# Two-layer attention and expert kernel: layer 0's experts weighted per token behind their last product, in place of weights spread by TensorE

### What does this kernel compute?

```python
xn = _layernorm(x)
x = x + _L0_attn_ref(xn, ...) + _L0_ffn_ref(xn, ...)
# _L0_ffn_ref, 8 experts, 128 wide:
weights = _routing_weights(x, Wr, temperature)      # one weight per token and expert
gate = jnp.einsum('btd,edi->beti', x, Wg)
up = jnp.einsum('btd,edi->beti', x, Wu)
h = jax.nn.silu(gate) * up
e_out = jnp.einsum('beti,eid->betd', h, Wd)
out = jnp.einsum('bte,betd->btd', weights, e_out)
# layer 1: xn = _layernorm(x); causal attention of 16 heads of 8, and experts picked by argmax
```

### What does the change do?

The product that spreads an expert's weights, the turn of the weights and their split into three bf16 parts are gone. `down0` now writes a bank of its own, from `glc` without the weight. VectorE then, for each of four token tiles, multiplies that bank by the token's weight (a value for each partition) and adds it to `x`, which holds the residual. The heads' products alone are in `ysum`, and are added to `x` before the last expert is.

```diff
 def expert(b, e):
     add(b, ("gate", e), "glu_a", e + 1)
     add(b, ("up", e), "glu_b", e + 1)
-    add(b, ("wb", e), "glu_c", e + 1)
+def down(b, e):
+    add(b, ("down", e), "weighted", NT * (e + 1))
...
# TensorE
-def turn_weights(up, claim): ...
 def expert0(e):
...
-    o = claim(("wb", e))
-    pe.wait_ge(sem["wT_copied"], up("wT_copied", 1))
-    pe.matmul(o, selw[:, e, :], wT[:, :], start=True, stop=True).then_inc(sem["wb_made"], 1)
 def down0(e):
-    pe.wait_ge(sem["glu_c"], up("glu_c", e + 1))
-    if e == 0 and b:
-        pe.wait_ge(sem["out_ready"], up("out_ready", 0))
-    add_product(glc[:, e % 2, :], wd[:, e, :], e == 0, e == NE - 1).then_inc(sem["down0_added"], 1)
+    o = claim(("down", e))
+    pe.wait_ge(sem["glu_b"], up("glu_b", e + 1))
+    for t in range(NT):
+        mm = pe.matmul(o[:, P * t:P * (t + 1)], glc[:, e % 2, P * t:P * (t + 1)], wd[:, e, :], start=True, stop=True)
+    mm.then_inc(sem["down0_made"], 1)
...
# VectorE
-def route_parts(up):
+def route_scale(up):
     step(up, "route0", dve.tensor_scalar(R[12], R[11], 0.5, None, ALU.mult))
-    step(up, "route0", dve.tensor_copy(wp[:, :, 0:NE], R[12]))
-    step(up, "route0", dve.tensor_tensor(R[13], R[12], wp[:, :, 0:NE], ALU.subtract))
-    step(up, "route0", dve.tensor_copy(wp[:, :, NE:2 * NE], R[13]))
-    step(up, "route0", dve.tensor_tensor(wp[:, :, 2 * NE:3 * NE], R[13], wp[:, :, NE:2 * NE], ALU.subtract))
-def copy_weights(b): ...
 def glu_fn(e):
...
-    dve.tensor_tensor(glu[:, :], glu[:, :], bank(b, ("up", e)), ALU.mult).then_inc(sem["glu_b"], 1)
-    dve.wait_ge(sem["glu_b"], up("glu_b", e + 1))
     if e >= 2:
-        dve.wait_ge(sem["down0_added"], up("down0_added", e - 1))
-    dve.wait_ge(sem["wb_made"], up("wb_made", e + 1))
-    dve.tensor_tensor(glc[:, e % 2, :], glu[:, :], bank(b, ("wb", e)), ALU.mult).then_inc(sem["glu_c"], 1)
+        dve.wait_ge(sem["down0_made"], up("down0_made", e - 1))
+    dve.tensor_tensor(glc[:, e % 2, :], glu[:, :], bank(b, ("up", e)), ALU.mult).then_inc(sem["glu_b"], 1)
+def weighted(e):
+    dve.wait_ge(sem["down0_made"], up("down0_made", e + 1))
+    if e == 0:
+        dve.wait_ge(sem["residual_loaded"], up("residual_loaded", 16))
+        dve.wait_ge(sem["route0"], up("route0", PER["route0"]))
+    if e == NE - 1:
+        dve.wait_ge(sem["heads_added"], up("heads_added", 1))
+    for t in range(NT):
+        if e:
+            dve.wait_ge(sem["weighted"], up("weighted", NT * (e - 1) + t + 1))
+        dve.scalar_tensor_tensor(x[:, t, :], bank(b, ("down", e))[:, P * t:P * (t + 1)], R[12][:, t, e:e + 1], x[:, t, :],
+                                 ALU.mult, ALU.add).then_inc(sem["weighted"], 1)
...
 for a in range(2):
+    if a:
+        weighted(3)
     glu_fn(4 * a)
     glu_fn(4 * a + 1)
...     # reciprocals of den
+    weighted(4 * a)
...
+    glu_fn(4 * a + 2)
     if a and more:
         split_h(up_next)
-    glu_fn(4 * a + 2)
+    weighted(4 * a + 1)
     normalize0(a, 0)
...
     glu_fn(4 * a + 3)
-dve.wait_ge(sem["down0_added"], up("down0_added", NE))
-dve.wait_ge(sem["residual_loaded"], up("residual_loaded", 16))
-dve.tensor_tensor(x1[:, :, :], x[:, :, :], ysum.rearrange("p (t d) -> p t d", t=NT), ALU.add)\
-    .then_inc(sem["x1_ready"], 1)
-dve.wait_ge(sem["x1_ready"], up("x1_ready", 1))
-moments(up, 1, x1)
+    weighted(4 * a + 2)
+dve.wait_ge(sem["out0_added"], up("out0_added", 2 * CH))
+dve.wait_ge(sem["weighted"], up("weighted", NT * (NE - 1)))
+dve.tensor_tensor(x[:, :, :], x[:, :, :], ysum.rearrange("p (t d) -> p t d", t=NT), ALU.add)\
+    .then_inc(sem["heads_added"], 1)
+weighted(NE - 1)
+moments(up, 1, x1, lambda t: dve.wait_ge(sem["weighted"], up("weighted", NT * (NE - 1) + t + 1)))
```

More of the change, by code:

```diff
@@ L70 @@
     "xT_made": 1, "hT_made": 1, "xT_copied": 1, "hT_copied": 1, "h_splits": 3, "x_splits": 2,
-    "z_made": 1, "route0": 37, "route_tanh": 1, "route_exp": 2, "wT_made": 1, "wT_copied": 1,
+    "z_made": 1, "route0": 33, "route_tanh": 1, "route_exp": 2,
     "v_made": 8, "v_copied": 8, "q_made": 16, "q_copied": 16, "q16_made": 16,
@@ L75 @@
     "den_made": 4, "rden_made": 4, "pv_half": 8, "spread_made": 8, "spread_copied": 8, "pv_made": 8, "oT_made": 8,
-    "out0_added": 8, "wb_made": 8, "gate_made": 8, "up_made": 8, "tanh_made": 8,
-    "glu_a": 8, "glu_b": 8, "glu_c": 8, "down0_added": 8,
-    "x1_ready": 1,
+    "out0_added": 8, "heads_added": 1, "weighted": NE * NT, "gate_made": 8, "up_made": 8, "tanh_made": 8,
+    "glu_a": 8, "glu_b": 8, "down0_made": 8,
     "stats1": 4, "moments1": 4, "biased1": 1, "scales1": 1, "xn1_ready": 4, "x1T_made": 1, "x1T_copied": 1, "splits1": 2,
@@ L176, in claims @@
                 add(b + 1, "hT", "hT_copied", 1)
-            if a == 0 and b == 0:
-                add(0, "wT", "wT_copied", 1)
             expert(b, 4 * a)
@@ L182, in claims @@
                 add(b, ("den", a, w), "rden_made", 2 * a + w + 1)
+            down(b, 4 * a)
             if a == 0:
@@ L190, in claims @@
                 spread_jobs(b, a)
+            down(b, 4 * a + 1)
             pv_jobs(b, a)
@@ L194, in claims @@
             expert(b, 4 * a + 3)
+            down(b, 4 * a + 2)
             if a == 0:
                 v_jobs(b, 1, range(NT))
-        if more:
-            q_jobs(b + 1, 0, range(Q_FIRST))
+            elif more:
+                q_jobs(b + 1, 0, range(Q_FIRST))
+            down(b, 4 * a + 3)
         if more:
@@ L243, in claims @@
             v_jobs(b + 1, 0, range(1, NT))
-            add(b + 1, "wT", "wT_copied", 1)
         else:
@@ L377, in build @@
         rw = sb("rw", [P, 12, NT], F32)
-        wpx = sb("wpx", [P, 24 * (NT - 1) + P], BF16)
-        wp = wpx[:, 0:24 * NT].rearrange("p (t n) -> p t n", t=NT)
-        wT = sb("wT", [P, S], BF16)
         mx = sb("mx", [P, 4, NT, HH], F32)
@@ L634, in route_product @@
                 mm.then_inc(sem["z_made"], 1)
-            def turn_weights(up, claim):
-                turn(claim("wT"), lambda t: wpx[:, 24 * t:24 * t + P], lambda t: pe.wait_ge(sem["route0"], up("route0", PER["route0"])) if t == 0 else None,
-                     BF16).then_inc(sem["wT_made"], 1)
             def turn_out1(up, claim):
@@ L718, in out0 @@
                     pe.wait_ge(sem["oT_made"], up("oT_made", CH * a + c + 1))
-                    add_product(oT[:, c % 2, :], wo0[:, CH * a + c, :], False, False).then_inc(sem["out0_added"], 1)
+                    n = CH * a + c
+                    if n == 0 and b:
+                        pe.wait_ge(sem["out_ready"], up("out_ready", 0))
+                    add_product(oT[:, c % 2, :], wo0[:, n, :], n == 0, n == 2 * CH - 1).then_inc(sem["out0_added"], 1)
                 def spreads0(a):
@@ L784, in _ @@
                     if a == 0 and b == 0:
-                        turn_weights(up, claim)
                         pe.wait_ge(s_const, 5)
@@ L861, in _ @@
                 pe.wait_ge(sem["route1"], up("route1", 7))
-                pe.wait_ge(sem["x1_ready"], up("x1_ready", 1))
+                pe.wait_ge(sem["heads_added"], up("heads_added", 1))
                 add_product(ohT, b2[:, :], True, False)
@@ L958, in _ @@
                     values0(up_next, claim_next, 0, range(1, NT))
-                    turn_weights(up_next, claim_next)
                 else:
@@ L1173, in _ @@
             pool.memset(gmT[:, :], 0.0).then_inc(s_clear, 1)
-            pool.memset(wpx[:, :], 0.0).then_inc(s_clear, 1)
-            pool.memset(wT[:, :], 0.0).then_inc(s_clear, 1)
             pool.memset(mpx1[:, :], 0.0).then_inc(s_clear, 1)
@@ L1222, in _, with moments @@
         def _(dve):
-            def moments(up, layer, src):
+            def moments(up, layer, src, wait=lambda t: None):
                 s, m, k = f"stats{layer}", f"moments{layer}", NT * layer
                 for t in range(NT):
+                    wait(t)
                     dve.bn_stats(st[:, k + t, :], src[:, t, :]).then_inc(sem[s], 1)
@@ L1442, in _ @@
             route_choose(up_first)
-            route_parts(up_first)
-            copy_weights(0)
+            route_scale(up_first)
             for b in range(BATCH):
@@ L1451, in glu_fn @@
                     if e:
-                        dve.wait_ge(sem["glu_c"], up("glu_c", e))
+                        dve.wait_ge(sem["glu_b"], up("glu_b", e))
                     dve.scalar_tensor_tensor(glu[:, :], act[:, e % 2, :], 1.0, bank(b, ("gate", e)), ALU.add, ALU.mult).then_inc(sem["glu_a"], 1)
@@ L1484, in _ @@
                         dve.reciprocal(rd[:, SEG * w:SEG * (w + 1)], bank(b, ("den", a, w))[:, 0:SEG]).then_inc(sem["rden_made"], 1)
+                    weighted(4 * a)
                     if a == 0:
                         queries16(up, 1, range(HH))
-                    if a == 0:
                         maxima0(b, 1)
@@ L1610, in _ @@
                     if more and slot == ROUTE_AT + 7:
[L1611 to L1614, removed]
+                        route_scale(up_next)
+                if not more:
```

(2 more changed lines are left out.)

### What does the profiler show before the change?

How to read it: one execution, slowest core, us unless ns; L and a number is a source line. 1 busy time by engine, 2 the same in 40 slices (tenths; PEclk the granted TensorE clock), 3 DMA queues, 4 the chain that set the end, 5 groups by cost and what they waited for, 6 DMA issues and landing times.

```text
span 1185.2 us, 34527 instructions
## 1 busy us (share of the span) xinstructions
PE 1093.9 (92%) x14608; PEld 769.1 (65%) x14608; DVE 770.6 (65%) x1820; ACT 562.0 (47%) x1033; POOL 255.2 (22%) x568
## 2 busy tenths in 40 slices
PE   5799999998999999999999999999999999999887
PEld 4577746776477764777557774677746777477653
DVE  7756776567765676646865578656776567753573
ACT  5434465253643547335563455634465254643235
POOL 1211043110422014220240203411043111412013
PEclk9899999999999999999999999999999999999898
DMA  7000310013000220003010030100310003000120
GB/s 288 21 4 2 95 26 20 4 34 63 25 21 4 71 40 12 21 2 94 17 30 3 2 94 17 30 3 2 95 26 20 4 22 76 16 21 3 62 47 11
DMA packets 34669, 42.96 MB, mean 36 GB/s; under 512 B 3562, under 2 KB 29170, under 8 KB 34482
## 3 DMA queue, kind: packets, MB, share of 16 engines
q1 hardware_dynamic: 34516, 40.76, 12.7%
HBM read 25.54 MB, written 15.20 MB: 34 GB/s over the span
## 4 chain that ended last, share of the span: by engine, by line
PE 65%; DVE 15%; POOL 6%; DMA 4%; issue 4%; ACT 4%; SPq 0%; POOLq 0%; DVEq 0%; ACTq 0%
PE banks L570 12%; DVE mx L1575 7%; PE banks L922 6%; PE banks L554 6%; PE banks L555 5%; PE banks L556 5%; POOL big L1198 5%; PE banks L906 4%; PE banks L894 4%; PE banks L563 3%; PE banks L776 3%; PE banks L748 3%; PE banks L804 2%; DMA KS<-scratch 2%; PE banks L891 2%
## 5 line engine op out<-in xcount | busy, mean ns | idle before, releaser
L1575 DVE TENSOR_REDUCE mx<-banks 128x1 f32<-128x384 f32 (+3 forms) x352 | 204.9, 633 | 80.1 <-PE banks L894 79.1
L1139 ACT ACTIVATE big<-banks 128x512 f32<-128x512 f32 (+1 forms) x352 | 177.3, 559 | 101.6 <-PE banks L906 99.1
L1217 POOL TENSOR_SCALAR_AFFINE_SELECT big<-big 128x128 f32<-128x128 f32 (+2 forms) x352 | 122.5, 348 | 430.4 <-ACT big L1139 420.1
L969 ACT ACTIVATE big<-banks 128x512 f32<-128x512 f32 x192 | 114.5, 598 | 149.1 <-PE banks L556 136.3
L1198 POOL TENSOR_SCALAR_AFFINE_SELECT big<-big 64x512 f32<-64x512 f32 x128 | 83.8, 655 | 326.8 <-ACT big L1056 312.3
L894 PE MATMUL banks<-KS,QS 96*128 96x384 bf16 (+3 forms) x512 | 117.8, 299 | 0.0
L906 PE MATMUL banks<-QS,KS 98*128 98x256 bf16 (+3 forms) x512 | 114.5, 300 | 2.9 <-DMA QS<-mrows 2.4
L1041 ACT ACTIVATE act<-banks 128x512 f32<-128x512 f32 x64 | 38.4, 600 | 141.5 <-PE banks L556 141.5
L922 PE MATMUL banks<-big 128*32 128x512 f32 (+3 forms) x1024 | 95.5, 445 | 7.6 <-POOL big L1217 7.2
L1469 DVE TENSOR_TENSOR oT<-banks,spread 128x512 f32<-128x512 f32 x64 | 42.8, 689 | 76.5 <-PE banks L570 46.5
L1113 ACT ACTIVATE act<-banks,small 128x512 f32<-128x512 f32 x64 | 44.0, 687 | 99.4 <-PE banks L556 99.4
(11 more groups left out here) (236 smaller groups left out, 2165.4 us busy)
## 6 DMA issues: line engine op xcount, KB each, us to landing
scratch<-big SPq DMA_DIRECT2D x16, 384.0 KB, 2.9
QS<-scratch SPq DMA_DIRECT2D x32, 192.0 KB, 4.0
KS<-scratch SPq DMA_DIRECT2D x32, 192.0 KB, 4.6
scratch<-big SPq DMA_DIRECT2D x16, 256.0 KB, 2.5
xin<-in_x SPq DMA_DIRECT2D x8, 256.0 KB, 2.8
x<-in_x SPq DMA_DIRECT2D x8, 256.0 KB, 3.1
scratch<-big SPq DMA_DIRECT2D x16, 128.0 KB, 2.4
out<-hn SPq DMA_DIRECT2D x8, 256.0 KB, 2.4
```

The costliest lines, as they stand in the source:

```text
L969: scalar.activation(dst, src, ACT.Copy).then_inc(sem[done], 1)
L1139: scalar.activation(ring[:, m % RING, 0:w * k], bank(b, ("scores1", m))[:, 0:w * k], ACT.Exp)\
L1217: pool.affine_select(out=block_, in_=block_, compare_op=ALU.is_ge, fill=0.0, base=0, pattern=[[0, k], [1, P]], channel_multiplier=-1).then ...
L1575: dve.reduce_max(mx1[:, 0, t, h0:h0 + k], bank(b, ("rough1", slot))[:, 0:w * k].rearrange("p (h k) -> p h k", h=k), AX)\
```

### What were the times without the change?

| what | before |
|---|---|
| median of 3 runs | 1191.04 us (1189.37 to 1196.14) |
| the profiled execution's own time | 1187.31 us |
| its span | 1185.2 us |
| PE busy | 1093.9 us (92%) |
| DVE busy | 770.6 us (65%) |
| ACT busy | 562.0 us (47%) |
| POOL busy | 255.2 us (22%) |
| granted clock, mean | 0.99 |

### What was expected?

TensorE, busy 92%, was taken as the bound: 16.6 us leave it, 7.4 are lost to mask waits, 9.2 kept; some 3 lost at layer 0's end, 1 or 2 perhaps returned. About 8 us gained gives 1183 us, range 1176 to 1189.

### Did it help?

Run time went down by 0.89%.

The changed kernel takes 1182.4 us (median of 7 runs, 1179.43 to 1183.9), the kernel before 1191.3 us (7 runs on the same chip, 1189.37 to 1196.35). The ratio is 0.9911, 95% interval 0.9888 to 0.9934. The gain isn't one of the clock: there the mean granted clock was 0.984 for the changed kernel and 0.986 for the kernel before.

The account below looks back on a forecast made before the run.

Parts of the forecast that it names:

- A product costs 0.23 us: On TensorE, each expert's spread product costs 0.23 us by neighbouring starts; eight and a turn of the weights make 2.07 us a sequence.
- Half of the products only lengthen the wait for GpSimd's masks: Between scores and sums, removing four spread products a sequence only lengthens TensorE's wait for masks: 7.4 us in all not kept.
- VectorE's new steps, which weight and add an expert's result, hurt only at the end of layer 0: VectorE's extra 2 us mostly fall into idle time; at layer 0's end they finish 0.4 us later, some 3 us in all.
- The price of a step: On VectorE, four 128-column steps take 1.11 us by the normalization's pace, so 32 steps take 8.9 us a sequence.
- The first sequence and the routing, 1 or 2 us: The shorter routing chain and first sequence may give back 1 or 2 us.

### Why was the prediction right?

The forecast was 1183 us, 8 us faster, and the kernel came out at 1182.4 us, 8.9 us faster (on a second chip 8.0). Its main steps hold, one term was missed, and some of the closeness in microseconds is luck. Most of the gain comes from four products a sequence and a turn of the weights that left TensorE where it waited for nobody, and it lasts only because VectorE lost a multiplication of each expert along with them.

**The cause of the gain.** TensorE sets the pace of layer 0 and lost eight 512-column products, and ahead of layer 0 a turn of the weights, in each sequence. What counted was what lies where TensorE waits for nobody. In the traces the eight layer 0 stages went from 555.3 to 546.4 us together, and the two stretches with products but no wait that absorbs them prove to be TensorE's: with experts 2, 3, 6 and 7 given their product back, the first grew by 0.44 us a sequence and the other by 0.45, and the whole kernel took 1199.96 us where before took 1192.78 us, more even than those products explain. VectorE's side is as needed. The kernel before had VectorE multiply three banks for each expert, the changed one multiplies two. With the third multiplication alone put back, into a tile that nothing reads, every product stayed off TensorE and the kernel took 1194.22 us against 1192.78 before: the gain was gone. Layer 0's stretches explain 7.9 us of that, 0.73 us a sequence at its end and 0.26 in its middle. The turn of the weights was not put back by itself; its 1.8 us are from the starts of before's rows.

**A product costs 0.23 us: right.** Two fewer shorten the stretch from the scores to the sums by 0.46 us in the first half (7.64 to 7.18) and 0.45 in the second.

**Half of the products only lengthen the wait for GpSimd's masks: right in layer 0.** 7.4 us were forecast to be lost there; the wait grew from 12.5 to 21.2 us, 8.7 more. Fifteen halves make 6.9 of it, 0.45 to 0.46 us each. Another 1.6 are the first half of the first sequence, where before had no such wait, as TensorE had waited 1.33 us for the split of the weights ahead of it; 0.3 are a longer wait in one sequence. In each half the stretch fell by 0.46 us and the sums behind it grew by 0.46. With those four products put back, the stretches and the wait (12.8 us) returned to what they had been. The masks, GpSimd's work that begins at the scores, end at the same time either way: the masked sums start 8.6 us behind the first scores in both kernels.

**VectorE's new steps, which weight and add an expert's result, hurt only at the end of layer 0: right.** Forecast were two products gained (0.46 us) and 0.4 us lost, 0.06 us net a sequence; measured 0.02, so 0.44 us lost, 3.5 us in all where the forecast said some 3. Behind that lie larger parts. TensorE reached expert 7's last product 0.7 us sooner, two products and a wait of 0.25 us for `glc`. All of it came back as a wait for layer 1's input, from 0.36 to 1.12 us a sequence. VectorE does expert 6's steps (1.12 us), the heads' sum (0.69) and expert 7's steps (1.13) back to back there. With expert 6's steps moved into VectorE's idle time the turn came 0.40 us sooner, and with the third multiplication back 0.73 us later. The whole kernel with the steps moved took 1181.33 us, and its four runs are too loose to tell the 1177 expected from the changed kernel's own time.

**The price of a step: a little low.** The forecast took 1.11 us for four from the normalization's pace; it is 1.12 to 1.13. VectorE's busy time rose by 16.5 us, 2.1 a sequence, where 2 was forecast. The Trainium skill, in VectorE: DVE Perf Modes, section The TRN2 errata, says that an operation of VectorE that reads SBUF pays a fixed extra latency per instruction, so that many small tiles pay it each time where one large tile pays once. The trace agrees, with instructions that read a bank of PSUM as well: four steps of 128 columns take 1.12 to 1.13 us, the one addition of a bank to `x` over the same 512 columns 0.69 us.

**What was missed: VectorE's third multiplication also held TensorE in the middle of layer 0.** The forecast let VectorE's savings fall into its idle time except at the end. At expert 3, though, `glc` came just too late, and the stretch behind the first half's sums fell by 0.69 us a sequence instead of 0.46. With only the multiplication put back it grew by 0.26 us. Over eight sequences that is 2 us. The gap is 0.11 us and a slower first instruction, and stands in no list of waits; only the distance between neighbouring rows, 0.35 us against 0.24, shows it.

**The first sequence and the routing, 1 or 2 us: not shown.** The first scores came 0.9 us sooner and the first layer 0 stage fell by 1.7 us, 1.0 more than a later one. But the first scores lie between 37.3 and 39.6 us over all the kernels tried, so that 0.9 us is within what comes and goes.

**What was luck.** The steady part of layer 0 is 5.6 us and the turn of the weights 1.8. Another 3.1 us are three gaps in the middle of the masked sums that no engine's work ends. They stood in the profiled execution of before and are absent from the changed kernel's, which has others of 0.65 to 0.7 us. And layer 1 got 2.0 us longer though most turns of the weights had left it, about as much as one sequence lost in whose layer 1 the clock was near its lower level from 253 to 261 us (0.53 and 0.61 of full speed). The forecast had none of these. They are as large as the terms that it argued about, and a total that agrees to 1 us doesn't show that its parts do.

**What stays open.** The four products that cost nothing inside layer 0 did cost time in all: put back they made the kernel 5.0 us slower than the changed one on the same chip (ratio to before 0.9981 against 0.9939, uncertain by about 4 us), and between two other comparisons, each with before on its own chip, the ratios were 0.9984 against 0.9911. By layer 0's stretches alone it should have been zero. So the statement that only half of TensorE's saving is kept is true of the stretches and too pessimistic for the time, by about 5 us. The excess lies in layer 1 and beside a lower granted clock (0.982 against 0.984 on average). An added tile without products did not cause it: that kernel took 1185.64 us. The clock can be a part of it and hardly all. Over the 101 runs here a kernel's time goes up by about 8 us as its mean granted clock goes down by 0.01, so a difference of 0.002 goes with under 2 us of the 5 (an estimate), and the kernel with the tile alone had 0.982 without the time. The rest, perhaps where in the longer instruction stream the engines pause, no run here tells. The kernel with the third multiplication back is open in the same way: it took 1194.22 us where its stretches give 1190.

### What carries over to other kernels?

Work taken off the bounding engine counts by the stretch: mark where that engine waits, and price what lies directly ahead of such a wait at nothing within its stage and the rest at the distance between neighbouring starts. Such a price holds for the stage alone: here four products that cost nothing in their stage still went with 5 us of the whole time. When work moves to an engine with idle time, look at the last few instructions ahead of a stage boundary, where its idle time is gone; here steps that fit anywhere else cost TensorE 0.7 us a sequence, and moving four of them earlier returned more than half. Compare stretches of a repeated loop between traces before comparing totals: undisturbed stretches agree to some 0.03 us, while totals carry several us of gaps and clock that belong to no edit.

### What did the runs show of the hardware?

The mean granted clock goes with the time within one kernel: among five runs of the changed kernel on one chip it was 0.990 at 1179.95 us and 0.982 at 1189.48 us. In its profiled execution on that chip the granted clock was at its lower level, 1.2 GHz, around 1104 us, as these windows show (length, then busy us of TensorE's matmuls and weight loads, VectorE, ScalarE and GpSimd, then the clock as a share of 2.4 GHz, and the DMA's share and GB/s). It was still at the higher level from 1096 to 1100 us, when TensorE was busy 1.57 of 4 us, in the wait of 4.79 us for the last sequence's layer 1 input. TensorE was busy 1.15 of 4 us in the first window, already at the lower level; in the second and third it was busy again and still, or in part, at the lower level:

```profile
1100.00:1104.00 4.00, 1.15 (x4) 0.72 (x4) 2.08 (x12) 0.15 (x1) 1.01 (x1) 0.51 0.00 0
1104.00:1108.00 4.00, 3.41 (x12) 3.15 (x13) 2.26 (x8) 0.44 (x1) 0.00 (x0) 0.50 0.02 4
1108.00:1112.00 4.00, 4.00 (x19) 3.19 (x19) 3.10 (x5) 0.63 (x1) 0.00 (x0) 0.71 0.00 0
1112.00:1116.00 4.00, 4.00 (x25) 3.02 (x25) 3.36 (x7) 2.51 (x6) 0.00 (x0) 1.00 0.35 126
```

Products of 512 columns, else 0.23 us apart, stood 0.43 us apart there:

```profile
1107.29 0.63 PE L555 MATMUL banks<-xTs,qk 128*128 128x512 f32 x1
1107.71 0.63 PE L553 MATMUL banks<-xTs,qk 128*128 128x512 f32 x1
```

TensorE also pauses up to 1.1 us where no other engine's work ends the pause, in the changed kernel for instance here (the wait list, us in total, times, longest):

```profile
PE banks L703 <- issue: 1.1, 1, 1.1
```

Such pauses move with an edit of the instruction stream and stay where they are without one. The changed kernel's two profiled executions, on different chips, have them at the same instructions: 1.12 and 1.06 us at this product, at 51.5 and 52.0 us; 0.46 and 0.48 us at a values product (L744), at 238.0 and 237.5 us; 0.38 and 0.19 us at L554, at 657.6 and 657.2 us. That speaks for a trait of the instruction stream as it lies and against an accident of one execution; before's three gaps at the masked sums, 2.4 us of idle time, may be of this kind, but only one execution of before was profiled. The Trainium skill, in Runtime: NRT & Kernel Launch, section Instruction fetch mechanics, says that engines refill their instructions in blocks while they execute, and that this is mostly hidden. No run here shows whether these pauses are refills.
